# An NF4 decoder on eight cores: two VectorE additions of the first code tile change their place in the order

**Trace summary.** How to read it: one execution, slowest core, us unless ns; L and a number is a source line. 1 busy time by engine, 2 the same in 40 slices (tenths; PEclk the granted TensorE clock), 3 DMA queues, 4 the chain that set the end, 5 groups by cost and what they waited for, 6 DMA issues and landing times. The chain is left out here.

```text
span 409.9 us, 5380 instructions; the slowest of 8 cores (399.9 to 409.9 us)
## 1 busy us (share of the span) xinstructions
PE 311.4 (76%) x1688; PEld 232.4 (57%) x1696; DVE 352.6 (86%) x471; ACT 298.1 (73%) x532; POOL 317.5 (77%) x251
## 2 busy tenths in 40 slices
PE   1949769798698867876557948778879777759876
PEld 0545458667376643443257748766647643359765
DVE  4499899997939999998798998999999998899990
ACT  0912869999989989775157477959997688949641
POOL 3958799897969999989626976699998869858940
PEclk9966999899989998969568969989998998869996
DMA  8981454677995355221140313655742434000000
GB/s 218 331 267 65 155 161 159 229 220 247 327 316 188 131 177 208 49 88 51 51 154 2 102 54 113 247 205 176 272 166 92 154 102 138 1 2 2 0 0 27
DMA packets 16796, 57.82 MB, mean 141 GB/s; under 512 B 4992, under 2 KB 6528, under 8 KB 12416
## 3 DMA queue, kind: packets, MB, share of 16 engines
q1 hardware_dynamic: 14320, 48.89, 35.0%
q10 hardware_dynamic: 2448, 8.59, 6.9%
HBM read 57.21 MB, written 0.26 MB: 140 GB/s over the span
## 5 line engine op out<-in xcount | busy, mean ns | idle before, releaser
L1227 DVE SCALAR_TENSOR_TENSOR ps<-sign,ps 128x1024 f32<-128x1024 bf16 (+1 forms) x170 | 201.8, 1187 | 14.9 <-ACT ps L957 3.1
L940 ACT ACTIVATE sign<-v,shift 128x1024 bf16<-128x1024 f32 (+1 forms) x170 | 183.1, 1126 | 6.7 <-DVE ps L1227 4.2
L558 POOL TENSOR_TENSOR pooled<-pooled,slope 128x1024 f32<-128x1024 f32 (+1 forms) x51 | 116.1, 2277 | 3.1
L544 POOL TENSOR_SCALAR slope<-v 128x1024 f32<-128x1024 f32 (+1 forms) x68 | 69.1, 1016 | 6.6 <-POOL pooled L558 2.2
L575 PE MATMUL ps<-xnT,q_ring 128*128 128x128 f32 x512 | 65.8, 292 | 3.9 <-DMA q_ring<-in_q 3.6
L575 PEld LDWEIGHTS ps<-xnT,q_ring 128*128 128x128 f32 x512 | 64.5, 208 | 4.5 <-DMA q_ring<-in_q 3.8
L575 PE MATMUL ps<-o_ring,oT 128*128 128x512 f32 x128 | 60.7, 618 | 0.8 <-ACT oT L881 0.8
L515 POOL TENSOR_TENSOR v<-v,inv 128x1024 f32<-128x1024 f32 (+1 forms) x17 | 31.4, 1847 | 36.2 <-DVE inv L1212 36.2
L553 POOL TENSOR_SCALAR slope<-slope 128x1024 f32<-128x1024 f32 (+1 forms) x51 | 51.4, 1008 | 3.0
L575 PEld LDWEIGHTS ps<-o_ring,oT 128*128 128x128 f32 x128 | 24.2, 200 | 26.7 <-issue 24.7
L957 ACT ACTIVATE ps<-v,shift 128x1024 f32<-128x1024 f32 (+1 forms) x17 | 18.6, 1095 | 16.2 <-DVE u L1238 9.8
(11 more groups left out here) (178 smaller groups left out, 483.5 us busy)
## 6 DMA issues: line engine op xcount, KB each, us to landing
q_ring<-in_q SPq DMA_DIRECT2D x16, 1024.0 KB, 7.1
o_ring<-in_o SPq DMA_DIRECT2D x16, 1024.0 KB, 6.6
kv_ring<-in_kv SPq DMA_DIRECT2D x16, 512.0 KB, 4.3
v<-in_gates ACTq DMA_DIRECT2D x11, 512.0 KB, 5.5
v<-in_downs ACTq DMA_DIRECT2D x4, 512.0 KB, 4.3
region<-in_w SPq DMA_DIRECT2D x1, 1024.0 KB, 8.4
region<-in_wb SPq DMA_DIRECT2D x1, 1024.0 KB, 7.0
v<-in_downs ACTq DMA_DIRECT2D x2, 352.0 KB, 3.9
```

Of the source, the lines that this page charges most:

```text
L544: pool.tensor_scalar(tile_slope(n, j % 2), v_n, factor * STEEP, -at * STEEP, ALU.mult, ALU.add).then_inc(s_pool_step, 1)
L558: pool.tensor_tensor(sum_n, sum_n, tile_slope(n, j % 2), ALU.add).then_inc(s_pooled if j == levels - 1 else s_pool_step, 1)
L940: act.activation(tile_sign(n, k), tile_v(n), ACT.Sign, bias=shift[:, SIGNED[k + 1]:SIGNED[k + 1] + 1], scale=shifts[SIGNED[k + 1]][0]).the ...
L1227: dve.scalar_tensor_tensor(tile_sum(n), tile_sign(n, k), half_rise(SIGNED[k + 1]), tile_sum(n), ALU.mult, ALU.add).then_inc(s_step, 1)
```

**Starting point.**

| what | before |
|---|---|
| time, median of 3 | 411.11 us (410.96 to 411.68) |
| time of the profiled execution | 411.87 us |
| span of the profiled execution, slowest core | 409.9 us (cores from 399.9 to 409.9) |
| VectorE (DVE) busy | 352.6 us, 86% |
| GpSimd (POOL) busy | 317.5 us, 77% |
| TensorE (PE) busy | 311.4 us, 76% |
| ScalarE (ACT) busy | 298.1 us, 73% |
| the 170 additions of L1227 | 201.8 us busy, 1187 ns each |
| the 17 block maxima of L1208 | 20.0 us busy, 1175 ns each |
| the chain of waits that ended last, VectorE's share | 12% of the span, from 330.9 us on |

**Task.**

```
def reference(x, ctx, ...):
    x = x + autocorrelation(layernorm(x), ctx, ctx)   # spectra, lags, top 9, softmax over the lags
    x = x + int8_linear(layernorm(x))
    x = x + attention(layernorm(x), ctx)              # 32 heads, 8 key heads
    x = x + moe_ffn(layernorm(x))
    x = x + group_mix(layernorm(x), ctx)
    x = x + permuted_mlp(layernorm(x))
    x = x + rope_attention(layernorm(x), ctx)         # 32 heads, 8 key heads
    return x + nf4_ffn(layernorm(x))

def nf4_quant_dequant(w):                             # for w1, w2 and w3 of nf4_ffn, blocks of 64
    absmax = max(abs(w), over each block)
    idx = searchsorted(bounds, w / absmax)            # 15 bounds, 16 levels
    return NF4_CODE[idx] * absmax
```

**Modification.**

`scale_tile(1)`, the block maxima of the second tile, moves from ahead of the first tile's ten additions to behind the second of them; for tiles 1 to 15 nothing in `codes` changes. The order strings of all five engines are new. In VectorE's new string the memsets of thread c stand ahead of the block maxima of tile 0, the first addition stands between `xn` and the products with the spectra (L1013), the second between these products and the maximum of the 8-bit weights (L1189), and three more stand ahead of the products of L1046 where four stood. In ScalarE's new string the copy of the first two spectra (L835) stands ahead of the loads of tiles 1 and 2, of the first sign (L957) and of the ring's first sign (L940). The loads on SyncE are in another order too.

```diff
@@ -186,28 +186,28 @@
 
 
 SYNC_ORDER = (
-    "i12 k2 q2 k2 q1 k1 i2 k3 i1 o2 q1 l3 q2 l3 i1 l2 k1 l1 i2 l2 o1 l3 k1 l2 q1 o1 l4 q1 l2 o1 l2 q1 k1 l3 o2 l1 k1 o2 q1 l1 k3 q1 k2 q2 o1 q1 o2 q2 o2 q1 "
...
+    "i12 k4 i1 q2 k1 o2 k1 i1 q1 k1 i1 o1 k1 q3 l4 k1 l1 k1 i1 o1 l2 q1 l3 q1 i1 l3 i1 l2 o1 l2 o1 q1 l1 k1 o1 l8 k1 o1 l1 o1 l1 k1 l1 k1 q2 k1 o1 k2 q4 o3 "
...
 )
 TENSOR_ORDER = (
-    "c3 k2 w2 k1 c1 w1 c1 k1 c1 k1 c2 k1 t1 k1 c1 t1 c1 k1 c2 t1 c7 t1 c3 k1 c3 t1 c3 t1 c3 t1 c2 t1 c6 t1 c1 k1 c3 t1 c6 k1 t1 c1 t1 c3 k1 c2 t2 c2 k1 c2 "
...
+    "c3 k2 w2 k1 c1 w1 k1 c2 k1 c2 t1 k1 c1 t1 k1 c1 k1 c4 t1 c4 t1 c6 t1 c3 t1 k1 c4 t1 c4 t1 c3 k1 c1 t1 c3 t1 c4 k1 c3 t1 c2 t1 c2 k1 c2 t1 c2 t1 k1 c2 "
...
 )
 SCALAR_ORDER = (
-    "s1 p2 s3 c1 k2 s1 c1 s3 k1 c2 k1 s1 k1 s6 c1 s1 k1 p1 k1 s2 t1 s1 c1 s2 k1 s2 c1 s3 c1 s1 t1 c1 p1 s1 c1 s2 c3 s1 c2 s1 t1 s2 c3 k1 s2 p1 c1 s1 c1 s2 "
...
+    "s1 c1 s1 p2 s2 c1 s1 k2 s1 k1 c1 k1 s1 c1 s2 k1 s4 k1 s1 c1 p1 s2 t1 s1 k1 s1 c1 s1 k1 s3 c1 s4 c1 s1 c2 t1 p1 s1 c1 s1 c3 s2 t1 c1 s1 c3 k1 s2 t1 s1 "
...
 )
 VECTOR_ORDER = (
-    "c1 s2 c3 w2 c2 w1 s5 w2 c1 s2 c2 s1 c1 s5 c2 s2 c1 s7 c1 s3 c1 s4 c1 s2 c1 s5 c1 s2 c1 s3 c1 s5 c1 s1 k2 s2 c1 s3 c1 s5 c1 s4 c1 s4 c1 s4 c1 s5 c1 s4 "
...
+    "c2 s2 c1 s1 c1 s1 w2 c2 w1 s1 w1 s2 w1 s1 c1 s3 c3 s4 c3 s10 c1 s2 c1 s2 c1 s2 c1 s1 c1 s4 c1 s6 c1 s5 c1 s1 c1 s6 c1 k2 s5 c1 s6 c1 s2 c1 s5 c1 s4 c1 "
...
 )
 GPSIMD_ORDER = (
-    "c1 n2 s12 n1 s3 w2 s1 w2 c2 s5 c1 s1 n1 s3 c1 s1 c1 s3 n1 s10 n1 s14 n1 s12 n1 s12 n1 k2 s8 c2 s2 k1 s1 n1 s7 c2 s2 c1 s1 c1 n1 k1 s3 k1 s9 k1 c1 k1 n1 "
...
+    "c1 n2 s12 n1 s4 w4 c2 s4 c2 s3 n1 s1 c1 s9 n1 s9 n1 s12 n1 s13 n1 s11 n1 s4 k2 s4 c2 s1 k1 n1 s8 c2 s2 c1 k1 c1 n1 k1 s6 k1 s3 c1 n1 s2 k1 s2 c1 s6 c1 "
...
 )
 
 
@@ -1215,9 +1215,12 @@
                 yield
                 yield from scale_tile(0)
                 for n in range(len(CODE_TILES)):
-                    if n + 1 < len(CODE_TILES):
+
+                    if 0 < n < len(CODE_TILES) - 1:
                         yield from scale_tile(n + 1)
                     for k in range(N_SIGNS):
+                        if (n, k) == (0, 2):
+                            yield from scale_tile(1)
                         yield
                         dve.wait_ge(s_sign, N_SIGNS * n + k + 1)
                         if k:
```

More of the change, by code:

```diff
@@ L188 @@
 SYNC_ORDER = (
-    "i12 k2 q2 k2 q1 k1 i2 k3 i1 o2 q1 l3 q2 l3 i1 l2 k1 l1 i2 l2 o1 l3 k1 l2 q1 o1 l4 q1 l2 o1 l2 q1 k1 l3 o2 l1 k1 o2 q1 l1 k3 q1 k2 q2 o1 q1 o2 q2 o2 q1 "
-    "o3 "
+    "i12 k4 i1 q2 k1 o2 k1 i1 q1 k1 i1 o1 k1 q3 l4 k1 l1 k1 i1 o1 l2 q1 l3 q1 i1 l3 i1 l2 o1 l2 o1 q1 l1 k1 o1 l8 k1 o1 l1 o1 l1 k1 l1 k1 q2 k1 o1 k2 q4 o3 "
+    "q2 o4 "
 )
 TENSOR_ORDER = (
-    "c3 k2 w2 k1 c1 w1 c1 k1 c1 k1 c2 k1 t1 k1 c1 t1 c1 k1 c2 t1 c7 t1 c3 k1 c3 t1 c3 t1 c3 t1 c2 t1 c6 t1 c1 k1 c3 t1 c6 k1 t1 c1 t1 c3 k1 c2 t2 c2 k1 c2 "
-    "t1 c1 k1 c1 t1 c1 k1 c1 t1 c1 t1 k1 c2 k1 c3 t1 c3 t1 c6 t1 c4 t1 c6 t1 c6 t1 c4 t1 c1 t1 c3 t1 c1 t1 c2 t1 c1 t1 c1 t2 c2 t2 c1 "
+    "c3 k2 w2 k1 c1 w1 k1 c2 k1 c2 t1 k1 c1 t1 k1 c1 k1 c4 t1 c4 t1 c6 t1 c3 t1 k1 c4 t1 c4 t1 c3 k1 c1 t1 c3 t1 c4 k1 c3 t1 c2 t1 c2 k1 c2 t1 c2 t1 k1 c2 "
+    "t1 c1 k1 c1 t1 c1 k1 c1 t1 c1 k1 c2 t1 k1 c2 t1 c5 t1 c6 t1 c4 t1 c7 t1 c1 t1 c3 t1 c5 t1 c4 t1 c1 t1 c1 t1 c1 t1 c1 t2 c2 t2 c1 "
 )
 SCALAR_ORDER = (
[5 rows of a table removed]
[5 rows of a table added]
 )
 VECTOR_ORDER = (
[3 rows of a table removed]
[3 rows of a table added]
 )
 GPSIMD_ORDER = (
-    "c1 n2 s12 n1 s3 w2 s1 w2 c2 s5 c1 s1 n1 s3 c1 s1 c1 s3 n1 s10 n1 s14 n1 s12 n1 s12 n1 k2 s8 c2 s2 k1 s1 n1 s7 c2 s2 c1 s1 c1 n1 k1 s3 k1 s9 k1 c1 k1 n1 "
-    "s3 c1 s2 k1 s1 c1 s2 n1 s1 c1 s7 c1 s4 n1 s1 c1 s8 c1 s5 n1 c1 k1 s10 c1 n1 s9 n1 s4 c1 s4 n1 s17 "
+    "c1 n2 s12 n1 s4 w4 c2 s4 c2 s3 n1 s1 c1 s9 n1 s9 n1 s12 n1 s13 n1 s11 n1 s4 k2 s4 c2 s1 k1 n1 s8 c2 s2 c1 k1 c1 n1 k1 s6 k1 s3 c1 n1 s2 k1 s2 c1 s6 c1 "
+    "s2 k1 s1 c1 n1 s6 c1 s3 n1 s1 c1 s9 c1 s4 c1 s1 n1 s7 k1 s3 c1 n1 s7 n1 s4 c1 s7 n1 s17 "
 )
```

**After the run.** New time over old: 1.0046, so close to no change.

The changed kernel is slower: 412.78 us (median of 20 runs, 410.79 to 414.13) against 411.17 us for the kernel before in the same series (20 runs, 409.14 to 415.50). The ratio is 1.0046, with a 95% interval from 1.0027 to 1.0065. Executions in which the cores of one die ran longer at a lower clock are left out of the ratios and of the means over executions.

The account below looks back on a forecast made before the run. VectorE, 86% busy, was taken as short of time almost everywhere. A gain of 1.3 less 0.4, about 0.9 us, or minus 0.4 us with a late table load, was weighed to 0.6 us: 410.5 us, between 408.4 and 412.8.

Parts of the forecast that it names:

- The second addition merely changes places with later work.: VectorE's start: behind the products it makes the lag search about 1.3 us later, the products of L1046 no later.
- The first addition runs from 15.0 to 16.3 us and pushes the products back by 0.4 us.: VectorE's wait before the products with the spectra: addition follows ScalarE's copy and two signs, net gain about 0.9 us.
- the table load: ScalarE's start: 1.28 us; if it stays behind the spectra copy, everything is 1.3 us later, minus 0.4 us.
- half of TensorE's multiplications: The spectra copy needs half of TensorE's 6.24 us from 8.63 us, so it starts at about 11.75 us.
- At most 1.3 us is to be had.: VectorE's start: only the first addition, 1.30 us, lands in the 5.70 us wait between xn and the products.
- The gain must last through the new orders.: The 370 us behind the start: new load order may change VectorE's 5.03 us wait by a microsecond or more.
- The way to the slower side that was named: First addition holds up the spectra, table load comes late, wait at 112 us lengthens by 1.5 us: about 413.0 us.
- the longer wait at 112 us: TensorE's wait for q weights, 3.63 us until 112.00 us: the new order of loads lengthens it by 1.5 us.

**Why the prediction was wrong.**

The forecast was 410.5 us, slightly faster, within 408.4 to 412.8 us; the kernel took 412.78 us against 411.17 us, ratio 1.0046 (1.0027 to 1.0065), so it moved the other way.

**The main cause.** In the new order two tiny VectorE operations of the lag search, a negation and a copy of 128x4 (L1020, L1029), start on every core of the profiled execution while GpSimd runs an addition of 2.34 us, and each is held up until that ends: they take 1.0 to 2.0 us and 1.34 us on the eight cores. Before, this happened on three cores of eight; on the other five the two took 0.17 to 0.44 us and 0.34 to 0.35 us. The search took 6.9 to 10.0 us before and 8.5 to 9.6 us after, and the result that the next layers wait for came at 45.2 us (median core) in place of 41.0 us, and at 45.6 us in place of 43.8 us on the latest core. Two pairs of runs show that this is what costs. With the operations as they are, the changed kernel has ratio 1.0046, and the same kernel with the two additions put back 0.9972 (410.40 us), though three of its cores still lost 1.3 us at the copy. With the two operations written as reductions, which take 0.19 us even inside GpSimd's addition, the two orders are at 0.9985 (409.98 us) and 0.9982 (409.83 us). So the move costs 0.7% where the search can be held up (0.6% in one series, where the changed kernel with the old order of the loads had 1.0034), and nothing that can be measured where it can't. The mean span of a core goes the same way: 408.3 us in the changed kernel, 406.2 us with the additions put back, and 406.2 and 406.1 us with the reductions in the two orders.

The Trainium skill, "SBUF — State Buffer", section "Who interferes with whom", says that VectorE and GpSimd share one pair of SBUF ports by an exclusive lock, that copies and tensor_scalar can need it, that two SBUF inputs need it against a GpSimd instruction that reads SBUF, and that tensor_reduce on this chip never does. The traces agree: 2.23 us (tensor_scalar), 1.34 us (copy) and 2.25 us (two SBUF inputs) where the three forms met a GpSimd addition, 0.19 us for tensor_reduce; each held-up one ended within 0.05 us of GpSimd's instruction.

**"The second addition merely changes places with later work."** This is the step that failed. The exchange itself was read rightly in its outcome: with the reductions, the search ends 2.5 us later with the additions moved (L1041 at 29.45 against 26.95 us, median core), and L1049 comes at the same time (42.1 against 42.2 us, median core), as two additions fewer stand between. What was left out is what else runs at the new time, a term put at nothing: 1.0 to 2.0 us and 1.34 us on each core. The trace of the kernel before showed a copy of 128x4 that took 1.34 us and a negation that took 2.23 us on the slowest core; this was the sign to look for. A row that the forecast started from agrees with it: `xn` (L999) took 1.30 us before, from 8.84 us on, while GpSimd ran a multiplication from 7.96 to 9.86 us, and takes 0.45 us in the changed kernel, where it starts ahead of that multiplication. On all cores it is 1.30 us in the four kernels with the memsets behind the first block maxima and 0.45 to 0.46 us in the seven others.

**"The first addition runs from 15.0 to 16.3 us and pushes the products back by 0.4 us."** Half wrong. The order of the work was read rightly, and the table load was off the path, but the copy of the spectra started at 12.53 us, not at 11.75 us, and the first sign 0.3 us after the copy's end. The addition took 1.23 us where 1.30 us was taken, and began at 16.06 us, 1.1 us later than in the sum, and the products at 17.20 us, 1.4 us later than before. The copy was expected after half of TensorE's multiplications; half of 6.43 us from 8.74 us on would be 11.96 us, and no run shows why it started 0.6 us behind that. With the first signs made ahead of the copy the products start at 15.9 to 17.4 us, but the kernel still takes 412.08 us (ratio 1.0035), so this was not the main term.

**"At most 1.3 us is to be had."** This agrees with the one execution that can show it, for cores that are not held up: with only the first addition moved and its sign early, six cores reached L1049 at 40.3 to 42.0 us, median 41.0 us over all eight, 1.2 us ahead of the 42.2 us with both additions put back and the reductions, where no core was held up. Two held-up cores at 44.0 and 45.1 us had the longest spans, and the time was 411.76 us.

**"The gain must last through the new orders."** The new orders cost the slowest core nothing. With the additions put back and all else new, the ratio is 0.9972 (0.9941 to 1.0003), and with the old order of the loads in the changed kernel 1.0034, as the changed kernel. The mean core is not quite as well off: its span is 406.2 us with the additions put back against 405.4 us for the kernel before in the same series. The way to the slower side that was named summed to 413.0 us, close to the measured 412.78 us, but this is chance: the table load was early, the longer wait at 112 us did not happen, and the first addition's delay of the products was not the main term.

**What stays open.** With only the second addition put back the kernel took 412.35 us (ratio 1.0065). Four of its cores were held up in the profiled execution, but its slowest core was not one of them, so this time is not fully explained. The new place of the memsets also makes GpSimd's work begin later (the addition that holds L1020 up begins at 21.55 us in the changed kernel and at 20.30 us before, each on its slowest core, with x there at the same time within 0.1 us), and no run shows what this alone does to the meeting of the two engines. A kernel with the early sign, the first addition moved and the reductions was not tried.

**What to carry to other kernels.**

Before work is moved ahead of a chain of small operations, look at what the other engines run at the chain's new time, on all cores: a 128x4 operation that takes over a microsecond, where it takes 0.17 us elsewhere, is waiting, though the profile counts it as busy. The time is that of the slowest core, so an order that puts nearly every core into such a wait loses even where the work itself is only exchanged. The form of a small operation can be worth more than its place: two of them rewritten as reductions took 2.8 us off the changed kernel (412.78 to 409.98 us, in two series; 0.6% by the ratios).

**What the runs showed of the hardware.**

- A VectorE tensor_scalar or copy of 128x4 with its operands in SBUF took 0.17 us at its shortest and up to 2.35 us when it started inside a 128x1024 addition of GpSimd. It was held up by GpSimd's tensor_scalar of 1.04 us as well (0.98 us for a negation that started 0.08 us behind one). Whatever its length above 0.2 us, it ended within 0.05 us of the end of the GpSimd instruction in which it had started, on every core of every profiled execution.
- scalar_tensor_tensor with both inputs in SBUF was held up in the same way (2.25 us); with one input in PSUM a single one kept 1.20 to 1.23 us at 128x1024 throughout. tensor_reduce took 0.19 us inside the same GpSimd addition.
- Whether a core is held up was decided by 0.1 us: L1020 at 20.52 us got in ahead of an addition that began at 20.62 us and took 0.17 us; on another core of the same execution L1020 at 20.84 us, 0.01 us behind one, took 2.35 us. The start of the work differed by up to 2.4 us between the cores of one run, with the arrival of x (4.9 to 8.3 us over the runs).
